# A graph network's first pass reordered, and its destination sums moved to other engines

## What was changed

First pass: on TensorE the hidden matmul moves behind the segment sum of the unit before. On ScalarE the relu of a unit moves into the next unit, ahead of its hot copies, and right behind it come the keys of the unit after. On the load queue the next unit's load stands ahead of the stores. Destination halves: four message and four key buffers; ScalarE copies each chunk's sums from PSUM into KEPT, and GpSimd adds the three parts with two additions.

```diff
# load queue
             def unit_pair(t, first, last=False):
                 for s in range(2):
                     u = t * 2 + s
+                    if not last:
+                        hold(sp, "sp", unit_terms, u + 1)
+                        hold(sp, "sp", unit_hot, u + 1)
+                        hold(sp, "sp", unit_copied, u + 1)
+                        unit_load(t + 1, s)
                     hold(sp, "sp", hot_copied, u * UG + UG)
...
-                    if not last:
-                        hold(sp, "sp", unit_terms, u + 1)
-                        hold(sp, "sp", unit_hot, u + 1)
-                        hold(sp, "sp", unit_copied, u + 1)
-                        unit_load(t + 1, s)
...
-                            hold(sp, "sp", dst_summed, 2 * k - 2 + n * 2 * NCH)
-                        sp.dma_start(MS[h].rearrange("p (g x) -> p g x", g=GC),
+                            hold(sp, "sp", dst_summed, 2 * k - 6 + n * 2 * NCH)
+                        sp.dma_start(MS[b].rearrange("p (g x) -> p g x", g=GC),
...
# GpSimd
+            def dest_sums(n):
+
+                def pair(t, first):
+                    for h in range(2):
+                        k = t * 2 + h
+                        kept = KEPT[h].rearrange("p (g a f) -> p g a f", a=3, f=F)
+                        hold(pool, "pool", sums_moved, k + (1 + n * NCH))
+                        nc.gpsimd.tensor_tensor(PARTSUM[h], kept[:, :, 0, :], kept[:, :, 1, :], ALU.add).then_inc(parts_added, 1)
+                        hold(pool, "pool", parts_added, k + (1 + n * NCH))
+                        nc.gpsimd.tensor_tensor(GR[:, bass.ds(k * GC, GC), :], PARTSUM[h], kept[:, :, 2, :], ALU.add).then_inc(sums_kept, 1)
...
# ScalarE, first pass
+            def relu(u, s, stores):
+
+                hold(act, "act", hid_done, u + 1)
+                if not isinstance(stores, int) or stores > 1:
+                    hold(act, "act", hid_put[s], stores * 16 - 16)
+                nc.scalar.activation(HTU[s], psW[1][:, 512:1024], ACT.Relu, bias=FB1[:, 0:1]).then_inc(hid_relu, 1)
+
+            def next_keys(u, s, loads, first):
+
+                hold(act, "act", unit_in[s], loads * 16 + 16)
+                if not first:
+                    hold(act, "act", unit_hot, u - 1)
+                nc.scalar.copy(SKB[s].rearrange("p (g q) t -> p g q t", g=UG), REC2[s][:, :, :, F + 3].unsqueeze(3).to_broadcast([P, UG, Q, 2]))\
+                    .then_inc(unit_keys, 1)
...
                     last.then_inc(rows_ready, 1)
+                    if not (first and s == 0):
+                        relu(u - 1, 1 - s, t + s)
+                    if not (final and s):
+                        next_keys(u + 1, 1 - s, t + s, first and s == 0)
                     if not first:
                         hold(act, "act", hot_put[s], t * 16)
                     for g in range(UG):
                         hold(act, "act", unit_turned, u * UG + g + 1)
                         nc.scalar.copy(ST0[s][:, g * 512:(g + 1) * 512], turn_banks[g % 2][:, :]).then_inc(hot_copied, 1)
                     hold(act, "act", attr_turned, u + 1)
...
                     nc.scalar.copy(AT, psW[1][0:Q * FD, 0:512]).then_inc(attr_copied, 1)
-                    hold(act, "act", hid_done, u + 1)
-                    if not first:
-                        hold(act, "act", hid_put[s], t * 16)
-                    nc.scalar.activation(HTU[s], psW[1][:, 512:1024], ACT.Relu, bias=FB1[:, 0:1]).then_inc(hid_relu, 1)
...
# ScalarE, destination halves
+            def keep(n, k, h, first):
+
+                hold(act, "act", dst_summed, k * 2 + (2 + n * 2 * NCH))
+                if not first:
+                    hold(act, "act", sums_kept, k + (n * NCH - 1))
+                nc.scalar.copy(KEPT[h], psM[:, h * 512:h * 512 + GC * W3]).then_inc(sums_moved, 1)
...
                         nc.scalar.copy(KD[h][:, :, :], doubled(DKB[:, sl], GC * Q)).then_inc(keys_doubled, 1)
+                        if not (first and b == 0):
+                            keep(n, k - 1, 1 - h, first and n == 0 and b < 3)
...
# TensorE
                 unit_turn(u + 1, 1, first, False)
                 unit_sum(u, 0, first)
+                unit_hidden(u + 1, False)
                 if not last:
                     unit_turn(u + 2, 0, False, False)
                 unit_sum(u + 1, 1, first)
+                if not last:
+                    unit_hidden(u + 2, False)
...
# VectorE, destination halves
-                def keep(k, h):
-                    hold(dve, "dve", dst_summed, k * 2 + (2 + n * 2 * NCH))
-                    v.tensor_reduce(GR[:, bass.ds(k * GC, GC), :], psM[:, h * 512:h * 512 + GC * W3].rearrange("p (g a f) -> p g f a", a=3, f=F),
-                                    AX.X, ALU.add).then_inc(sums_kept, 1)
...
-                            if s == 0 and not start:
-                                keep(k - 1, 1 - h)
```

More of the change, by code:

```diff
@@ L43 @@
 CPAIRS = NCH // 2
+DEEP = 4
+QUADS = NCH // DEEP
 NSUB = NG * P
@@ L237, in gnn_kernel @@
         assert NG * 17 + NB * W3 // 2 <= BIG
+        KEPT = [TA[:, h * 384:(h + 1) * 384] for h in range(2)]
+        PARTSUM = [TA[:, 768 + h * GC * F:768 + (h + 1) * GC * F].rearrange("p (g f) -> p g f", g=GC) for h in range(2)]
         SUMS = hots[:, 0:NB * 17].rearrange("p (j k) -> p j k", j=NB)
@@ L245, in gnn_kernel @@
         ST = [hots[:, h * 2048:(h + 1) * 2048].bitcast(BF16) for h in range(2)]
-        MS = [hots[:, 2048 + h * 768:2048 + (h + 1) * 768].bitcast(BF16) for h in range(2)]
-        KC = [hots[:, 3584 + h * 32:3584 + (h + 1) * 32] for h in range(2)]
+        MS = [t[:, o + h * 768:o + (h + 1) * 768].bitcast(BF16) for t, o in ((hots, 2048), (parts, 0)) for h in range(2)]
+        KC = [hots[:, 3584 + h * 32:3584 + (h + 1) * 32] for h in range(DEEP)]
         MP = [parts[:, h * 768:(h + 1) * 768].bitcast(BF16) for h in range(2)]
@@ L332, in gnn_kernel @@
         tables_made = sem("tables_made")
-        st_in, msg_put, ms_in = ([sem(f"{n}{h}") for h in range(2)] for n in ("st_in", "msg_put", "ms_in"))
+        st_in, msg_put = ([sem(f"{n}{h}") for h in range(2)] for n in ("st_in", "msg_put"))
+        ms_in = [sem(f"ms_in{b}") for b in range(DEEP)]
         rows_ready, found, found_read, found_free, index_ready = (
@@ L339, in gnn_kernel @@
         dst_hot, dst_summed, sums_kept = sem("dst_hot"), sem("dst_summed"), sem("sums_kept")
+        sums_moved, parts_added = sem("sums_moved"), sem("parts_added")
         keys_cast, keys_doubled = sem("keys_cast"), sem("keys_doubled")
@@ L534, in dest_pass, with quad @@
             def dest_pass(n):
-                def pair(t, first):
-                    for h in range(2):
-                        k = t * 2 + h
+                def quad(t, first):
+                    for b in range(DEEP):
+                        k = t * DEEP + b
                         if not first:
-                            hold(sp, "sp", dst_summed, 2 * k - 2 + n * 2 * NCH)
-                        sp.dma_start(MS[h].rearrange("p (g x) -> p g x", g=GC),
-                                     msgs[bass.ds(k, 1), :, :, :].rearrange("a p g x -> p (a g) x")).then_inc(ms_in[h], 16)
+                            hold(sp, "sp", dst_summed, 2 * k - 6 + n * 2 * NCH)
+                        sp.dma_start(MS[b].rearrange("p (g x) -> p g x", g=GC),
+                                     msgs[bass.ds(k, 1), :, :, :].rearrange("a p g x -> p (a g) x")).then_inc(ms_in[b], 16)
                         if n == 0:
-                            sp.dma_start(KC[h].rearrange("p (g q) -> p g q", g=GC),
-                                         key4[bass.ds(k, 1), :, :, :].rearrange("a p g q -> p (a g) q")).then_inc(ms_in[h], 16)
+                            sp.dma_start(KC[b].rearrange("p (g q) -> p g q", g=GC),
+                                         key4[bass.ds(k, 1), :, :, :].rearrange("a p g q -> p (a g) q")).then_inc(ms_in[b], 16)
                 sp.wait_ge(found, NG * (n + 1))
@@ L551, in dest_pass @@
                         sp.wait_ge(key_put[h], 16 * UG * NCH)
-                loop_pairs(sp, pair, end=CPAIRS)
+                loop_pairs(sp, quad, end=QUADS)
             for n, name in enumerate(NAMES):
@@ L681, in source_pass @@
                 loop_pairs(pool, pair, end=CPAIRS)
+            def dest_sums(n):
[7 more added lines that the diff above has]
+                        nc.gpsimd.tensor_tensor(GR[:, bass.ds(k * GC, GC), :], PARTSUM[h], kept[:, :, 2, :], ALU.add).then_inc(sums_kept, 1)
+                loop_pairs(pool, pair, end=CPAIRS)
             for n in range(len(NAMES)):
                 source_pass(n)
+                dest_sums(n)
         @block.scalar
@@ L754, in _, with unit_pair @@
             XPF = XP.rearrange("p j a k -> p (j a k)")
-            def unit_pair(t, first):
+            def relu(u, s, stores):
[9 more added lines that the diff above has]
+                    .then_inc(unit_keys, 1)
+            def unit_pair(t, first, final=False):
```

(59 more changed lines are left out.)

## The program it belongs to

```python
h = relu(layernorm(x))
# layer 0: summed over the source
msg = w[:, None] * h[src] * h[dst] / (5.0 + 0.9 * h[src] + 0.1 * h[dst])
x = x + f(h) + segment_sum(msg, src, N)
# layer 1: two relational convolutions; layer 2: two steps with a net on the edges and a GRU
W = (relu(edge_attr @ fw1 + fb1) @ fw2 + fb2).reshape(-1, 16, 16)
m = einsum('ei,eio->eo', hx[src], W)
agg = segment_sum(m, dst, N) / max(deg, 1)
# layer 3: agg[dst] += h[src] * outdeg[src] ** -0.5, times indeg[dst] ** -0.5
```

## Baseline

| | |
|---|---|
| time, median of three (lowest, highest) | 20117.51 us (20080.78, 20123.74) |
| the profiled execution, and its span | 20081.38 us, 20079.6 us |
| granted TensorE clock, mean | 0.723 |
| busy: PE, DVE, ACT, POOL | 10832.0, 14912.6, 4484.6, 10330.4 us |
| stretch 5811 to 8537 us (first pass): PE, DVE, ACT, POOL busy; granted clock | 1675.25, 1773.63, 1149.70, 1457.97 of 2726 us; 0.57 |
| stretch 10203 to 10726 us (first destination half): PE, DVE, ACT busy; clock; DMA share | 187.60, 333.48, 53.99 of 523 us; 0.50; 0.47 |
| stretch 12367 to 12740 us (second destination half): PE, DVE, ACT, POOL busy; clock; DMA share | 191.57, 343.62, 28.86, 12.05 of 373 us; 0.50; 0.49 |

### Its profile

How to read it: one execution, slowest core, us unless ns; L and a number is a source line. 1 busy time by engine, 2 the same in 40 slices (tenths; PEclk the granted TensorE clock), 3 DMA queues, 4 the chain that set the end, 5 groups by cost and what they waited for, 6 DMA issues and landing times.

```text
span 20079.6 us, 448007 instructions
## 1 busy us (share of the span) xinstructions
PE 10832.0 (54%) x126768; PEld 7596.1 (38%) x126768; DVE 14912.6 (74%) x22546; ACT 4484.6 (22%) x15807; POOL 10330.4 (51%) x11351
## 2 busy tenths in 40 slices
PE   1634454444546666645644655577774777763224
PEld 1533344444434444445533555333333333332113
DVE  3846676776756666689967988899998899995007
ACT  0000000000014444433312332133331333322331
POOL 0026777777765555547721774155550455532771
PEclk9867888878765555578856887688885788875555
DMA  8001111111113332323342333322223222233344
GB/s 328 18 14 30 32 30 33 30 32 30 30 54 95 95 95 95 95 79 118 118 95 72 118 117 117 94 106 102 106 106 100 92 104 103 105 107 101 141 141 109
DMA packets 1540031, 1802.64 MB, mean 90 GB/s; under 512 B 1066442, under 2 KB 1250554, under 8 KB 1462394
## 3 DMA queue, kind: packets, MB, share of 16 engines
q1 hardware_dynamic: 1218394, 1339.64, 21.2%
q0 software_dynamic: 293936, 297.88, 4.7%
q10 hardware_dynamic: 27120, 157.58, 1.9%
HBM read 1135.91 MB, written 658.41 MB: 89 GB/s over the span
## 4 chain that ended last, share of the span: by engine, by line
issue 29%; POOL 28%; DVE 18%; PE 13%; DMA 4%; ACTq 3%; ACT 2%; DVEq 2%; SPq 0%; POOLq 0%
POOL rec_rows L582 13%; POOL msg_rows L582 12%; PE psW L1238 4%; ACTq L751 3%; DVE NORM L1876 3%; DVE hots L1903 3%; PE psW L1124 2%; PE psW L1139 2%; DMA hots<-msg_rows 2%; PE psM L1279 2%; DVE TA L1869 2%; DVE AR L1740 1%; POOL parts L667 1%; PE psM L1231 1%; PE psT L1120 1%
## 5 line engine op out<-in xcount | busy, mean ns | idle before, releaser
L582 POOL DMA_INDIRECT msg_rows<-parts,DPX x4800 | 4661.8, 971 | 2291.9 <-issue 1393.8
L582 POOL DMA_INDIRECT rec_rows<-big,PUT x3224 | 3183.7, 987 | 1046.8 <-issue 978.6
L1238 PE MATMUL psW<-FW,hids 64*128 64x512 f32 x7680 | 2656.8, 770 | 719.0 <-DVE NORM L1876 600.8
L1903 DVE TENSOR_TENSOR hots<-COL1B,KD 128x2048 bf16<-128x2048 bf16 x1200 | 1429.7, 1219 | 1519.5 <-ACT KD L941 1435.3
L1869 DVE TENSOR_REDUCE TA<-NORM 128x64 f32<-128x1088 f32 x1440 | 1836.0, 1275 | 0.0
L1876 DVE TENSOR_TENSOR NORM<-psW,AR 128x1024 f32<-128x1024 f32 x1440 | 1736.2, 1214 | 54.0 <-PE psW L1238 32.4
L1212 PE MATMUL psW<-TA,hots 128*128 128x128 bf16 x11520 | 976.5, 253 | 1107.7 <-ACT TA L818 1036.7
L582 POOL DMA_INDIRECT key_rows<-keys,DPX x960 | 957.0, 997 | 1184.4 <-ACT keys L771 945.0
L1279 PE MATMUL psM<-hots 128*128 128x48 bf16 x19200 | 957.3, 213 | 1105.9 <-DVE big L1891 504.9
L667 POOL TENSOR_TENSOR parts<-TB,parts 128x512 bf16<-128x512 f32 x480 | 559.2, 1165 | 1926.2 <-ACT parts L829 1921.3
L1848 DVE TENSOR_TENSOR hids<-psW,TB 128x512 f32<-128x512 f32 x1920 | 1302.9, 682 | 259.8 <-PE psW L1212 225.2
(11 more groups left out here) (400 smaller groups left out, 25643.6 us busy)
## 6 DMA issues: line engine op xcount, KB each, us to landing
hots<-hot_rows SPq DMA_DIRECT2D x600, 1024.0 KB
hots<-msg_rows SPq DMA_DIRECT2D x600, 384.0 KB, 3.2
hot_rows<-hots SPq DMA_DIRECT2D x240, 512.0 KB, 4.1
hids<-hid_rows SPq DMA_DIRECT2D x240, 512.0 KB
msg_rows<-parts,DPX POOLq DMA_INDIRECT x4800
rec_rows<-TB ACTq DMA_DIRECT2D x4, 16800.0 KB, 102.4
TB<-rec_rows SPq DMA_DIRECT2D x240, 280.0 KB, 3.1
hid_rows<-hids SPq DMA_DIRECT2D x240, 256.0 KB, 2.1
```

Source lines behind the costliest of these rows:

```text
L582: return nc.gpsimd.indirect_dma_start(out=rows[:, :], out_offset=bass.IndirectOffsetOnAxis(ap=idx, axis=0), in_=slot[:, c * w:(c + 1) * w] ...
L1238: last = mm(psW[g % 2][:, b * 512:(b + 1) * 512], HT2[h][rows, g * P:(g + 1) * P], FW2[rows, :], start=True, stop=True)
L1903: v.tensor_tensor(D[s].rearrange("p (c k t) -> p c k t", c=16, t=2), pair_cols(COL1B, 16, P), pair_keys(KD[h][:, s * 16:(s + 1) * 16, :], ...
```

## A guess before measuring

Bounds: a serial loop in the first pass, two buffers in the first destination half, VectorE in the other four. 20117 - 470 - 190 - 180 gave about 19280 us; predicted 19290, range 19090 to 19530.

## On the chip

Faster: a run takes 3.8% less time than it did.

The changed kernel takes 19355.53 us (19324.23 to 19366.04) against 20114.53 us, both medians of four executions, a ratio of 0.9623 with a 95% interval of 0.9606 to 0.964: 759 us less. The profiled execution, the fastest of the four, has a span of 19322.4 us, 757.2 us less than before.

The account below looks back on a forecast made before the run.

Parts of the forecast that it names:

- the direction: Whole kernel: faster with chance 0.94, the same 0.03, slower 0.03.
- the largest term: First pass: a unit falls from 11.36 to 9.4 us, 240 x 1.96 = 470 us less.
- a serial loop of keys, one-hot, turning, hidden matmul and relu: First pass: this loop sets the pace at 11.36 us a unit; keys copied ahead free VectorE from waiting for relu.
- VectorE's own loop: First pass: next loop, 7.85 us to the last bf16 split, 0.85 segment sum, about 0.4 semaphores: 9.1 us a unit.
- 0.4 for semaphores: First pass: about 0.4 us of semaphores a unit within the 9.1 us loop.
- 0.3 us a unit for ScalarE's register loads: First pass: block-number loads, once in two units, add some 0.3 us, an estimate; 9.4 us taken.
- two buffers set the pace and four take the round trip off: First destination half: 2.85 us a chunk with four buffers against 4.43, 190 us less over 120 chunks.
- ScalarE and GpSimd idle there: Other four halves: copies and adds fit beneath one-hots, about 2.5 us a chunk of 2.89 stays, 180 us less.
- the way to a slower kernel: GpSimd's adds slow one-hots from 1.22 to 1.7 us, reordered first pass gains nothing: 20300 us; chance of slower 0.03.

## Afterwards

### Why the prediction was right, and which of its terms was not

The forecast was 19290 us (19090 to 19530); 19355.53 us was measured, and the direction, the stages and the largest term hold. The sum had three terms.

**First pass: forecast 470 us, measured 539.** The main cause of the outcome is here: the next unit's one-hot no longer waits for the relu, which ends a serial loop of keys, one-hot, turning, hidden matmul and relu. A unit went from 11.36 to 9.10 us. The step that VectorE's own loop then sets the pace, from one-hot to last bf16 split, segment sum and next one-hot in 9.1 us, is what the profile after shows: VectorE waits for the segment sum ahead of 238 of 240 one-hots. That its length came out to the hundredth is luck: the forecast had 7.85 us to the split, 0.85 for the sum and 0.4 for semaphores, and the units of the changed kernel have 7.63, 0.71 and 0.77 in the mean. No run shows the 0.4; the two gaps around the sum take the 0.77. The step that added 0.3 us a unit for ScalarE's register loads was wrong; the keys come seven microseconds ahead, and the loads lie within a gap of 3.44 us in which nobody waits for them. That the parts of the reordering need each other was shown by undoing them one at a time: with ScalarE's old order under TensorE's new one a unit took 13.09 us; with the loads asked for behind the stores again 14.30 us; with the keys alone at their unit's start, but ahead of relu, 9.83 us; with the hidden matmul ahead of the segment sum 9.67 us. So three quarters of the gain, 11.36 to 9.67 us, come without TensorE's new order. The early loads give nothing by themselves that was measured, they are what the early keys need. Between the 13.09 and the 9.83 us only relu's place differs, so the cut between a unit's relu and the next keys is the part that carries most: 3.26 us a unit under the new order of TensorE.

**First destination half: forecast 190 us, measured 196.6.** The step that two buffers set the pace and four take the round trip off holds: with the four buffers, and the sums back on VectorE, this half took 344.7 us instead of 530.7; the moved sums made it 334.1.

**The other four halves: forecast 180 us, measured 62.5.** This is the step that failed: that ScalarE and GpSimd idle there, so that the copies and additions fit beneath the one-hots and 2.5 us a chunk is left of 2.89. They were idle and they do fit, but 2.80 us is left. A one-hot beside GpSimd's additions takes 1.395 us at the median instead of 1.217, about 0.4 us a chunk by the mean of 1.412 in the second half's steady part (2 x 0.195), which gives back most of the 0.56 us reduction. I had named that slowdown, at 1.7 us, only as the way to a slower kernel, and put none of it into the likeliest case. With the additions cut to an eighth of their elements the one-hots were back at 1.226 us and a chunk at 2.67 us. So taking the contention away brings 0.13 of the missing 0.30 us. The rest doesn't come because VectorE then waits 0.30 us a chunk for TensorE's sum over the buffer that its next one-hot writes (0.05 with the full additions): a second limit close behind the first, which the forecast left out too.

The Trainium skill bears on that step: "Perfetto Trace Analysis", in its section "Optimizing Scalar/DVE Operations", warns that VectorE and GpSimd share an SBUF port, so that moving work from one to the other might not help. The trace agrees in the main: a reduction of 0.56 us taken off 480 chunks, 269 us of VectorE's work, brought 62.5.

### What to carry to other kernels

When no engine of a stage is full, look for the loop that its waits close, find the instruction in it that needn't be there, and then price the next loop: here VectorE's own, 9.1 us by the rows of before, was measured as 9.10, though its parts were each off. A reorder like this comes in parts that need each other; the early copy needs the early load, or the load's whole latency lands on the engine. Work moved from VectorE to an idle GpSimd is not free even where it fits: price VectorE's own instruction as it runs beside GpSimd, before the gain is summed.

### What the runs showed of the hardware that was not expected

The slowdown goes both ways. GpSimd's two additions of 128 elements a partition took 1.242 and 1.122 us at the median beside the one-hots, and 0.452 us at the least; one of 16 elements took 0.22 us when begun in a gap between two one-hots and 0.84 to 1.20 beside them (GpSimd's spans are rough). Cutting the elements to an eighth left the medians at 0.850 and 1.188 us, but freed VectorE: its one-hot went from 1.395 to 1.226 us.

The Trainium skill, page "SBUF — State Buffer", section "SBUF: two separate sides", calls the port of these two engines an exclusive lock, also for a VectorE instruction with two SBUF inputs beside a GpSimd one that reads SBUF, as here: the first to start holds it for its whole instruction and the other blocks. The trace agrees on both sides. Of the 1200 full additions 1184 ended 0.30 to 0.32 us after the end of a one-hot, and every small one that took over 0.5 us ended 0.06 to 0.10 us after one: an addition that starts during a one-hot waits it out and does its own work then. The next one-hot is held up by what is left of that work. One that began at 11803.84 us, 0.31 us ahead of an addition's end, took 1.395 us; the next, 0.39 us ahead of one, took 1.471; alone it is 1.217. So the slowdown depends on who starts first: in the first pass of the kernel before, a one-hot that began 0.04 us behind a GpSimd instruction of 0.64 us took 1.681 us.

On TensorE a wait takes time even when it holds nothing up. With the small additions TensorE passed its three semaphore waits ahead of a chunk's first sum 0.15 us apart in 82 of 110 chunks, and the sum's weights were loaded 0.42 us after the one-hot's end.

TensorE's clock does not explain the differences: in the second destination half it was granted 0.50, the lower of its two levels (1.2 GHz), before and after, and in the first pass 0.57 before and 0.59 after, with 0.59 or 0.60 also where parts of the reordering were undone and a unit took 9.67 to 14.30 us.
